# Flamingo block: the first phase's order of work laid out anew around the attention units

### Which function is being tuned?

```python
for each of 16 tiles of 128 rows x 1024 columns (f32):
    x = x + tanh(g_xattn[0]) * softmax(ctx @ layernorm(x).T / sqrt(128), axis=1) @ ctx      # stage A
    q = int8-style rounding of layernorm(x) with two input scalings                          # stage B
    x = x + tanh(g_ffn[0]) * quantized_down(round(clip(silu(gate(q)) * up(q))))              # stages B, D
    x = x + tanh(g_xattn[1]) * Wo @ windowed_attention(Wq @ layernorm(x), Wk @ ctx, Wv @ ctx)  # stages D, C, E
    # 8 heads of 16 channels, a window of 16 columns around each of the 1024 columns
    x = x + tanh(g_ffn[1]) * layernorm(relu(x @ up)**2 @ down + top2_sum(x @ router) * (x @ fc1 @ expert @ fc2))
```

### What does the change do?

Every engine's list of the first phase is reordered. On TensorE `scores` of unit 0 comes ahead of `values` of the previous tile's unit 3; the k projection moves from the middle of the step to just behind `scores` 1; `values` 0 to 2 each stand one place later against the scores; the two transposes of the rounded inputs stand next to each other; `windows` 3 comes before the gate and up products. On ScalarE the copy for k, `copy_v` 3, `exponential` 3 and the normalisation of the next tile come earlier, and rounding up and taking the rounding constant off become two places in the list. On VectorE `subtract_max`, `turn_probs` and `divide` are spread between the other stages' work, and the moments of stage A come behind the gate and up reads. On GpSimd the first half of the key masks comes ahead of the residual of stage D, the second half to the end of the step. `cmix` is loaded in two halves of two units, each on a semaphore of its own. In the second phase `spread` is issued between the two banks of the first chunk instead of behind both.

The core of the diff (the lists of VectorE and the first half of ScalarE's are left out):

```diff
@@ -381,19 +385,20 @@
                     if C:
                         place_v(c, 0)
                         place_v(c, 1)
+                    if live(i - 2, T):
+                        if C:
+                            sp.wait_ge(S["vT_done"], UNITS * c + 2)
+                        sp.dma_start(cmix[:, 0:2], mixed_of(i - 2)[:, 0:2]).then_inc(S["cmix_in0"], 16)
                     if i + 1 < T:
                         sp.wait_ge(S["sim_done"], i + 1)
                         sp.dma_start(ctxT[:], ctx_t[i + 1]).then_inc(ctxT_in, 16)
                     if C:
                         place_v(c, 2)
                         place_v(c, 3)
-                    if C:
-                        sp.wait_ge(S["vT_done"], UNITS * (c + 1))
+                    if live(i - 2, T):
+                        sp.dma_start(cmix[:, 2:4], mixed_of(i - 2)[:, 2:4]).then_inc(S["cmix_in1"], 16)
                     if live(i - 1, T) and i > 1:
                         sp.dma_start(ctxc[1 - p][:, PAD:PAD + D], ctx_in[i - 1]).then_inc(S[f"ctxc_in{1 - p}"], 16)
-                    if live(i - 2, T):
-                        sp.dma_start(cmix[:], ctx_mix[i - 2].rearrange("p (u b n) -> p u b n", u=UNITS, b=2)) \
-                            .then_inc(S["cmix_in"], 16)
 
                 steps(T, LAG, step)
 
@@ -439,31 +444,33 @@
                             if b:
                                 pool.wait_ge(S["qx_ready"], b * 2 - 1 + n)
                             pool.tensor_tensor(xs[n][:], xb[:], inv[:], ALU.mult).then_inc(S["xs_ready"], 1)
-                    if i + 1 < T:
-                        mean_a(i + 1)
-                    if DD:
-                        pool.wait_ge(S["y_read"], d + 1)
-                        pool.tensor_tensor(x2[p][:], x2[p][:], x1[p][:], ALU.add).then_inc(S["x2_ready"], 1)
-                        rstd("c", 2, d)
+                    if DD:
                         pool.wait_ge(S["k_copied"], d + 1)
                         if d == 0:
                             pool.wait_ge(product_stored, 16 * KL)
                         if C:
                             pool.wait_ge(S["s_done"], c * UNITS + 3)
+                        if d:
+                            pool.wait_ge(S["kz1_ready"], H4 * d)
                         masks(0, KH, "kz0_ready")
+                        pool.wait_ge(S["y_read"], d + 1)
+                        pool.tensor_tensor(x2[p][:], x2[p][:], x1[p][:], ALU.add).then_inc(S["x2_ready"], 1)
                     if i + 1 < T:
+                        mean_a(i + 1)
                         deviation_a(i + 1)
                     if DD:
-                        if C:
-                            pool.wait_ge(S["s_done"], c * UNITS + UNITS)
-                        pool.wait_ge(S["kz0_ready"], H4 * (d + 1))
-                        masks(KH, UP, "kz1_ready")
+                        rstd("c", 2, d)
                     if B:
                         pool.wait_ge(S["gact_ready"], b + 1)
                         pool.wait_ge(S["gu_read"], b + 1)
                         pool.tensor_tensor(uact[:], gact[:], uact[:], ALU.mult).then_inc(S["prod_ready"], 1)
                     if A:
                         rstd("b", 1, a)
+                    if DD:
+                        if C:
+                            pool.wait_ge(S["s_done"], c * UNITS + UNITS)
+                        pool.wait_ge(S["kz0_ready"], H4 * (d + 1))
+                        masks(KH, UP, "kz1_ready")
 
                 steps(T, LAG, step)
                 src, hi, lo, stage = fc1_pieces[-1]
@@ -520,6 +527,9 @@
                     act.wait_ge(S["scale_ready"], b + 1)
                     act.activation(xs[n][:], xs[n][:], ACT.Identity, bias=roundc[:], scale=small_b[:, 4 + n:5 + n]) \
                         .then_inc(S["xs_rounded"], 1)
+
+                def drop_round(b, n):
+
                     act.wait_ge(S["xs_rounded"], 2 * b + n + 1)
                     if b:
                         act.wait_ge(S["qT_done"], 2 * b - 1 + n)
...
                     if B:
                         copy_q(b, 1)
                     if E:
                         act.wait_ge(S["x3_ready"], e + 1)
                         act.dma_start(x3_dram[e], x3o[:]).then_inc(S["x3_stored"], 16)
+                    if i + 1 < T:
+                        square_a(i + 1)
+                    if C:
+                        copy_v(c, 3)
+                        exponential(c, 3)
+                    if i + 1 < T:
+                        normalise_a(i + 1)
                     if DD:
                         act.wait_ge(S["rstd_c"], d + 1)
                         if d:
                             act.wait_ge(S["q_done"], d)
                         act.activation(xn2[:], x2[p][:], ACT.Identity, bias=stats[2][:, 13:14],
                                        scale=stats[2][:, 15:16]).then_inc(S["xn2_ready"], 1)
-                    if C:
-                        copy_v(c, 3)
-                        exponential(c, 3)
                     if B:
                         act.wait_ge(S["gact_ready"], b + 1)
                         act.activation(sig[:], gact[:], ACT.Tanh, scale=0.5).then_inc(S["tanh_done"], 1)
-                    if i + 1 < T:
-                        normalise_a(i + 1)
                     if DD:
                         act.wait_ge(S["q_done"], d + 1)
                         if C:
@@ -878,11 +894,12 @@
 
                 def step(i, p, turn):
                     (a, b, d, c, e), (A, B, DD, C, E) = tiles_of(i)
+                    if C:
+                        scores(c, 0)
                     if E:
                         values(e, 3)
                     if C:
                         windows(c, 0)
-                        scores(c, 0)
                     if A:
                         pe.wait_ge(S["xn_ready"], a + 1)
                         take("big0")
@@ -891,6 +908,11 @@
                     if C:
                         windows(c, 1)
                         scores(c, 1)
+                    if DD:
+                        pe.wait_ge(S[f"ctxc_in{p}"], 16 * (d // 2 + 1))
+                        take("big0")
+                        project(big0, wk, ctxc[p][:, PAD:PAD + D]).then_inc(S["k_done"], 1)
+                        free["big0"] = ("k_copied", d + 1)
                     if A:
                         pe.wait_ge(ctxT_in, 16 * (a + 1))
                         pe.wait_ge(S["xnT_copied"], a + 1)
@@ -905,13 +927,15 @@
                         take("tbank")
                         transposes(tbankb, qi, KI, identb).then_inc(S["qiT_done"], 1)
                         free["tbank"] = ("qiT_copied", d + 1)
+                    if C:
+                        values(c, 0)
+                        scores(c, 2)
                     if E:
                         pe.wait_ge(S["oc_ready"], UNITS * (e + 1))
                         take("big0")
                         project(big0, wo, oc).then_inc(S["o_done"], 1)
                         free["big0"] = ("x3_ready", e + 1)
                     if C:
-                        values(c, 0)
                         windows(c, 2)
                     if DD:
                         pe.wait_ge(S["qiT_copied"], d + 1)
@@ -922,34 +946,26 @@
                                                 wd[:, k, HALF * h:HALF * h + HALF], start=(k == 0), stop=(k == KI - 1))
                         ins.then_inc(S["y_done"], 1)
                         free["big1"] = ("y_read", d + 1)
-                    if C:
-                        scores(c, 2)
-                        values(c, 1)
                     if B:
                         pe.wait_ge(S["qx_ready"], 2 * b + 1)
                         take("tbank")
                         transposes(tbankb, qx[0], KD, identb).then_inc(S["qT_done"], 1)
                         free["tbank"] = ("qT_copied", 2 * b + 1)
-                    if DD:
-                        pe.wait_ge(S[f"ctxc_in{p}"], 16 * (d // 2 + 1))
-                        take("big0")
-                        project(big0, wk, ctxc[p][:, PAD:PAD + D]).then_inc(S["k_done"], 1)
-                        free["big0"] = ("k_copied", d + 1)
+                    if B:
+                        pe.wait_ge(S["qx_ready"], 2 * b + 2)
+                        take("tbank")
+                        transposes(tbankb, qx[1], KD, identb).then_inc(S["qT_done"], 1)
+                        free["tbank"] = ("qT_copied", 2 * b + 2)
+                    if C:
+                        values(c, 1)
+                        scores(c, 3)
+                        windows(c, 3)
                     if A:
                         pe.wait_ge(S[f"ctxa_in{p}"], 16 * (turn + 1))
                         pe.wait_ge(S["simp_ready"], a + 1)
                         take("big1")
                         project(big1, simp, ctxa[p]).then_inc(S["context_done"], 1)
                         free["big1"] = ("x1_ready", a + 1)
-                    if B:
-                        pe.wait_ge(S["qx_ready"], 2 * b + 2)
```

(102 more changed lines are left out.)

### What did one profiled run look like?

How to read it: one execution, slowest core, us unless ns; L and a number is a source line. 1 busy time by engine, 2 the same in 40 slices (tenths; PEclk the granted TensorE clock), 3 DMA queues, 4 the chain that set the end, 5 groups by cost and what they waited for, 6 DMA issues and landing times. The chain is left out here.

```text
span 1621.7 us, 33226 instructions
## 1 busy us (share of the span) xinstructions
PE 1433.4 (88%) x14386; PEld 962.7 (59%) x14386; DVE 746.1 (46%) x1342; ACT 564.3 (35%) x823; POOL 331.2 (20%) x434
## 2 busy tenths in 40 slices
PE   6577888888888887757999999999999999999997
PEld 3345555555555554536657666676576666766764
DVE  2247777777777787565352141141231311411403
ACT  1366565566666555225531112211111121111110
POOL 2245444444444444201210000000000000000000
PEclk9688899988999898868999999999999999999999
DMA  9323333333333322425632011020020010200100
GB/s 349 135 91 94 110 111 111 114 117 107 112 109 120 107 70 74 145 73 203 234 104 79 1 42 38 1 79 1 1 79 1 25 55 1 78 1 1 53 1 27
DMA packets 75353, 131.86 MB, mean 81 GB/s; under 512 B 10440, under 2 KB 43976, under 8 KB 75208
## 3 DMA queue, kind: packets, MB, share of 16 engines
q1 hardware_dynamic: 69520, 116.52, 22.1%
q10 hardware_dynamic: 5688, 13.22, 2.2%
HBM read 93.01 MB, written 18.87 MB: 69 GB/s over the span
## 5 line engine op out<-in xcount | busy, mean ns | idle before, releaser
L1213 DVE TENSOR_TENSOR hT<-h,hT 128x512 bf16<-128x512 f32 x80 | 54.9, 694 | 463.0 <-ACT hT L1139 462.2
L1378 PE MATMUL yb<-down_hi,hT 128*128 128x512 bf16 x1024 | 238.8, 379 | 0.0
L1160 ACT ACTIVATE h<-ub 128x512 f32<-128x512 f32 x64 | 38.2, 597 | 425.4 <-PE ub L1361 425.3
L1378 PEld LDWEIGHTS yb<-down_hi,hT 128*128 128x128 bf16 x1024 | 100.2, 98 | 110.9
L1361 PE MATMUL ub<-xT_hi,up_hi 128*128 128x256 bf16 x1024 | 132.8, 273 | 9.7 <-DVE h L1278 8.4
L1361 PE MATMUL ub<-xT_hi,up_lo 128*128 128x256 bf16 x1024 | 132.7, 273 | 0.0
L1361 PE MATMUL ub<-xT_lo,up_hi 128*128 128x256 bf16 x1024 | 132.7, 273 | 0.0
L1378 PE MATMUL yb<-down_lo,hT 128*128 128x512 bf16 x512 | 121.0, 379 | 0.0
L869 PE MATMUL pvbank<-vbd,probsT 128*32 128x136 f32 x1024 | 60.5, 308 | 67.4 <-DMA vbd<-nbv 41.5
L1361 PEld LDWEIGHTS ub<-xT_hi,up_hi 128*128 128x128 bf16 x1024 | 99.5, 98 | 27.7 <-DVE h L1278 9.7
L1361 PEld LDWEIGHTS ub<-xT_lo,up_hi 128*128 128x128 bf16 x1024 | 100.2, 98 | 11.6
(11 more groups left out here) (213 smaller groups left out, 2581.0 us busy)
## 6 DMA issues: line engine op xcount, KB each, us to landing
vbd<-vT SPq DMA_DIRECT2D x224, 68.0 KB
x_tiles<-in_x SPq DMA_DIRECT2D x16, 512.0 KB, 6.5
ctxa<-in_ctx SPq DMA_DIRECT2D x16, 512.0 KB, 7.3
ctxT<-in_ctx_t SPq DMA_DIRECT2D x16, 512.0 KB, 3.8
ctxc<-in_ctx SPq DMA_DIRECT2D x16, 512.0 KB, 3.7
cmix<-in_ctx_mix SPq DMA_DIRECT2D x16, 512.0 KB, 4.5
x_scratch<-x3o ACTq DMA_DIRECT2D x16, 512.0 KB, 3.4
x_tiles<-x_scratch SPq DMA_DIRECT2D x16, 512.0 KB, 5.6
```

Of the source, the lines that this page charges most:

```text
L1160: act.activation(h32[b][:], ub[:, b, :], ACT.Relu).then_inc(S["relu_done"], 1)
L1213: dve.tensor_tensor(half_[:, 1, :], h32[b][:], half_[:, 0, :], ALU.subtract).then_inc(S["hid_lo"], 1)
L1378: ins = pe.matmul(yb[:, r, HALF * h:HALF * h + HALF], hT[n % 2][:, xa, k, P * r:P * r + P], w[wa][:, k0 + k, HALF * h:HALF * h + HALF], st ...
```

### How fast was the old version?

| quantity | value |
|---|---|
| median time, 3 runs | 1622.82 us (1622.4 to 1623.2) |
| profiled execution, its time / its span | 1623.3 us / 1621.7 us |
| first phase in the profile | to about 750 us |
| second phase | from about 750 us to the end |
| busy share of the span: TensorE, VectorE, ScalarE, GpSimd | 88%, 46%, 35%, 20% |
| window 400 to 440 us: busy TensorE / VectorE / ScalarE / GpSimd | 33.66 / 31.20 / 24.12 / 16.41 us |
| granted TensorE clock, 400 to 440 us / 760 to 800 us | 0.91 / 1.00 |

### Faster or slower?

Faster: a run takes 2.6% less time than it did.

The changed kernel takes 1580.86 us (median of 4 runs, 1579.99 to 1583.29), the kernel before 1623.01 us: a ratio of 0.9743, 95% interval 0.9726 to 0.9760. Its profiled execution took 1579.99 us, with a span of 1578.2 us.

What follows compares the result with a forecast made beforehand. The prediction took TensorE to bound the first phase's step, VectorE close behind. From 1622.8 us it subtracted 38 us for the first phase and 6 us for the second, giving 1579 us, between 1558 and 1607 us.

Steps and rivals of the forecast that it cites:

- The three waits go almost wholly: First phase: TensorE's waits for unit 3's value blocks, mixed columns and transposed probabilities, 5.6 us per step, almost wholly vanish.
- The new waits are 2.8 us per step: First phase, TensorE: scores 0 waits 1.1 us for q's copy, the second transpose 1.0 us; with signals about 2.8 us.
- VectorE's 0.5: First phase: VectorE, with 29 us of ordered work per step, binds here and there for another 0.5 us.
- The step is worth 2.3 us, the first phase 38 us: First phase: a step gains about 2.3 us; over 16 steps and some filling and draining, 38 us.
- The spread is worth 6 us: Second phase: VectorE's scaling no longer waits for the router's spread; 6 of TensorE's 8.4 us of waiting are won.
- The way to the other side, a tighter list that makes engines wait in line: VectorE's or ScalarE's list waits for something late; TensorE loses 1 us per step net, about 1635 us; slower had 0.08.

### Why was the prediction right in its sum and wrong in its parts?

The time was forecast as 1579 us, between 1558 and 1607, and is 1580.86. The main cause of the gain: TensorE no longer stands still twice in each step for unit 3's value blocks and for the mixed columns, two waits of nearly 3 us with 1.1 us of work between them, which also threw its clock to half for the 4.9 us behind them. Two small moves do all of it and more: doing scores 0 ahead of the previous tile's values 3 and copying unit 3's values earlier, alone in the kernel before, brought 1562.3 us, with the mixed columns in halves and the router's spread 1554.1 us. (The mixed columns in halves, alone in the kernel before, brought 1585.0 us.) The rest of the new order gives 27 us back. That the forecast came within 2 us is luck: inside the step two errors cancelled, and over the whole the first phase's 4.6 us too few were made good by 4 us too many of the spread.

- *The three waits go almost wholly.* Right. From 240 to 600 us the kernel before waited 26.6 us for value blocks, 21.3 us for mixed columns and 6.6 us for turned probabilities, the forecast's 5.6 us per step; none of the three is left in the changed kernel.
- *The new waits are 2.8 us per step and VectorE's 0.5.* This step failed. TensorE waits 4.7 to 5.2 us per step after the change against 5.8 before, so waiting fell by 0.6 to 1.1 us, not by 2.3. The copy of q was sized right (1.2 us waited, 1.1 us forecast). The second transpose of the rounded inputs waits 2.5 us and not 1.0: the copy that frees its bank stands behind another 1.1 us pass in ScalarE's list, and the forecast had only the copy's own length. A third wait, 1.1 us per step for `copy_v` before `windows` 1, had not been foreseen. VectorE's 0.5 did not show in TensorE's waits.
- *No term for the clock.* This was left out of the sum. The granted clock of the steady part rose from 0.90 to 0.97, and the same products took 30.0 to 30.5 us per step and not 31.6. That is 1.1 to 1.6 of the 2.2 us that a step gained, and it made good what the new waits had been undersized by: the forecast of 2.3 us per step came out by two errors of opposite sign. That the clock counts by itself was shown by filling the two waits of the kernel before with products that nobody reads: nothing was removed, the clock went to 1.00, and the time fell to 1605.4 us, by 18 us, or 1.1 us per step. So of the faster products in the changed kernel not all need have reached the step; how much did there was not tried by itself.
- *The step is worth 2.3 us, the first phase 38 us.* The step gained 2.2 us, the first phase 33.4 us: 15 steps' 33.0 us, while 3.2 us more in the filling and 3.6 us less in the draining cancel.
- *The spread is worth 6 us.* It was 10 us: with it alone the kernel took 1612.3 us and the second phase was 9.7 us shorter. All of the idle time at its products went (9.7 us), where the forecast counted 6 of 8.4.
- *The way to the other side, a tighter list that makes engines wait in line.* It happened in part: setting two users of one bank next to each other costs 32 us. Keeping them apart by values 1 and scores 3 in the changed kernel, with windows 3 put behind the context product, brought 1548.4 us, the wait from 38.4 to 8.6 us over the run and the clock to 1.00. It did not outweigh the gain.

What stays open: how the 32 us divide between wait and clock, and the 61 us of unit 3's two moves between the one and the other, was not tried apart, and why the three moves together (1554.1 us) and the changed kernel with the transposes apart (1548.4 us) differ by 6 us was not looked into.

### What carries over to other kernels?

Price the wait at a bank that passes from user to user by where the copy that frees it stands in the copying engine's list, not by the copy's own length (2.5 us for a copy of 1.0 us here). Behind short waits of TensorE look at the granted clock, and price it with them: here it fell in every step behind two waits that stood close together, and in 6 of 12 steps behind a single one of 2.5 us. Before a whole order is laid out anew, try the single moves that aim at the largest waits: here two of them were worth 61 us, and the whole order 33 in the same phase.

### What did the runs show of the hardware?

Waits of 2.95 and 2.76 us with 1.1 us of products between them were followed by a granted clock of 0.50, the 1.2 GHz level, for 4.9 us, and so in step after step: the first group of `windows` products behind the second wait took 1.19 or 1.20 us in each of the 11 steps from 190 to 585 us, and 0.71 us behind a wait at 1.00 in the changed kernel. One wait alone was enough in part of the steps: in the changed kernel, with a wait of 1.2 us and one of 2.5 us some 20 us apart, the clock fell to 0.50 for some 3 us behind the wait of 2.5 us in 6 of the 12 steps from 160 to 600 us, and was 1.00 in the others; with the mixed columns in halves, alone in the kernel before, it fell behind the one wait of about 3 us that was left in 6 of 12. What sets these steps apart from the others stays open. Nine products of 0.24 us in each of the two waits of the kernel before kept it at 1.00.
